# Layer 1's last four row scores in one run over two projection banks and two weighing banks, and six score units of layer 0 ahead of its first weighing

## What was changed

Heads 12 to 15 of layer 1's row scores, which were two runs of two in the `mps` banks, become one run of four: heads 12 and 13 go to the two `ops` banks, heads 14 and 15 to the two `mps` banks. It waits for layer 0's third value tile of batch n and its row maxima to have been read from `ops`; layer 0's weighings 0 and 6, the first into each `ops` bank, wait until VectorE has reduced heads 12 and 13. Score unit 5 of layer 0 goes ahead of the first weighing, and unit 8 behind a half value projection and the transpose of x. Layer 0's queries of batch m go behind half a key projection and layer 1's score unit 3. ScalarE reads the transposed x after exponential 9 instead of 8.

```diff
@@ -251,7 +251,6 @@
         N_KEY_CONST_DMA = 4 + 2
         N_CONST_DMA = 8 + 4 + 1 + 1
-        QUADS = 12
         ROWS1 = tuple(range(8)) + (10, 11, 8, 9) + tuple(range(12, H))
         block = ctx.enter_context(nc.Block())
@@ -281,6 +280,12 @@
         def row_bank(i):
             return mps[0:T, i, 0:S] if i < 2 else sps[0:T, i - 2, 0:S]
+
+        def row_bank1(h):
+
+            if h < 12:
+                return row_bank(h % 4)
+            return ops[0:T, h - 12, 0:S] if h < 14 else mps[0:T, h - 14, 0:S]
         def heads1(g):
@@ -571,7 +576,7 @@
                     pe.wait_ge(max_done[0], (b + 1) * H + H)
                 for h in heads:
                     r = slice(64 * (h % 2), 64 * (h % 2) + 64)
-                    pe.matmul(row_bank(h % 4 if h < QUADS else h % 2), qh1[r, h // 8, h % 8 // 2, :], KA[r, h, 0:S],
+                    pe.matmul(row_bank1(h), qh1[r, h // 8, h % 8 // 2, :], KA[r, h, 0:S],
                               start=True, stop=True, tile_position=(64 * (h % 2), 0)).then_inc(max_full[1], 1)
             def transpose_max1(b):
@@ -613,6 +618,8 @@
                 pe.wait_ge(exp_done[layer], b * 12 + u + 1)
                 p = prob[0:rows, u % NPROB, :]
+                if layer == 0 and u in (0, 6) and b > 0:
+                    pe.wait_ge(max_done[1], b * H - H + 13 + u // 6)
                 if layer == 1 and c == 0 and g >= 2:
                     pe.wait_ge(o_done[1], b * 4 + g - 1)
                 elif layer == 1 and c == 0 and with_layer0:
@@ -666,9 +673,12 @@
                 if half == 1:
                     mm.then_inc(proj_full[i], 1)
-            def late_rows1(first, b):
+            def late_rows1(b, m):
                 if b is not None:
-                    rows1(range(first, first + 2), b)
+                    if m is not None:
+                        taken(pe, "V0.2", m)
+                        pe.wait_ge(max0_read, m + 1)
+                    rows1(range(12, H), b)
             def body(b, n, m, parity):
@@ -706,24 +716,23 @@
                         value_tile1(u, b, 1 - parity, (k,))
                 v1(3, 0)
-                late_rows1(12, b)
+                late_rows1(b, n)
                 s0(2)
                 v1(3, 1)
                 s0(3)
                 v1(4, 0)
                 s0(4)
-                late_rows1(14, b)
+                s0(5)
                 w0(0)
-                s0(5)
                 s0(6)
                 v1(4, 1)
                 if b is not None:
                     transpose_max1(b)
                 s0(7)
-                s0(8)
                 v1(5, 0)
                 if m is not None:
                     transpose_x(0, m)
+                s0(8)
                 s0(9)
                 w0(4)
                 s0(10)
@@ -734,10 +743,10 @@
                 w0(8)
                 s1(2)
+                k1(0, (0,))
+                s1(3)
                 if m is not None:
                     queries0(m)
-                s1(3)
-                k1(0, (0,))
                 s1(4)
                 k1(0, (1,))
                 s1(5)
@@ -964,7 +973,7 @@
                     if u == 6 and b is not None:
                         values1(4, b)
                         row_max1(b)
-                    if u == 8 and m is not None:
+                    if u == 9 and m is not None:
                         transposed_x(0, m)
                     if u == 9 and b is None:
                         split_ctx_hi(m, 1 - parity)
@@ -1131,7 +1140,7 @@
                 dve.wait_ge(max_full[layer], b * H + i + 1)
                 if layer:
                     at = ROWS1[i]
-                    bank = row_bank(at % 4 if i < QUADS else at % 2)
+                    bank = row_bank1(at)
                 else:
                     at, bank = 4 * (i % 4) + i // 4, row_bank(i % 4)
                 nc.vector.tensor_reduce(mx[layer][0:T, at:at + 1], bank, AX.X, ALU.max).then_inc(max_done[layer], 1)
```

## What the kernel has to compute

```python
# layer 0                                   # x (32, 112, 256), context (32, 375, 256)
xn = layer_norm(x, ln_gamma, ln_beta)
q = xn @ bit_quant(Wq).T + bq               # k, v from context in the same way
scores = einsum('bqhd,bkhd->bhqk', q, k) * 16 ** -0.5
out = einsum('bhqk,bkhd->bqhd', softmax(scores), v)
x = x + (out @ bit_quant(Wo).T + bo)
# layer 1
normed = x * rsqrt(mean(square(x)) + 1e-6) * norm_w
q, k, v = split_heads(normed @ wq), split_heads(context @ wk), split_heads(context @ wv)
attn = softmax(einsum('bhqd,bhkd->bhqk', q, k))
x = x + einsum('bhqk,bhkd->bhqd', attn, v) @ wo
```

## Where the time went without the edit

| what | value |
|---|---|
| time, median of 3 (lowest to highest) | 1541.24 us (1540.56 to 1541.49) |
| profiled execution, its time | 1540.73 us |
| profiled execution, its span | 1539.0 us |
| mean granted TensorE clock | 0.989 of full |
| busy: PE, DVE, ACT, POOL | 97%, 69%, 72%, 60% |
| PE's share of the chain that ended last | 94% |
| L926, ACT, one exponential (768 in all) | 538 ns mean |
| L1137, DVE, one row maximum out of mps (576) | 542 ns mean |
| L574, PE, row scores of layer 1: into mps / into sps | 320 / 192 matmuls |

### Profiler output for the unedited kernel

The page is one execution under the profiler, slowest core; times in us unless marked ns, Lnnn a source line. Parts: engine busy times, 40 slices in busy tenths (PEclk is TensorE's granted clock), DMA queues, the critical chain, the costliest instruction groups (busy, mean ns, idle before and its releaser), DMA issues.

```text
span 1539.0 us, 50661 instructions
## 1 busy us (share of the span) xinstructions
PE 1495.2 (97%) x20548; PEld 1063.8 (69%) x20548; DVE 1063.5 (69%) x2787; ACT 1115.6 (72%) x2501; POOL 919.2 (60%) x1036
## 2 busy tenths in 40 slices
PE   4799999999999999999999999999999999999998
PEld 2477667777667777667777667777667776667775
DVE  7776777666777676777666777666777666767653
ACT  4577777777777777777777777777777777777764
POOL 4365656655656655656665656665666655666643
PEclk8799999999999999999999999999999999999999
DMA  5533343332343332343332343332343332343311
GB/s 153 134 68 66 61 80 73 67 71 63 64 80 71 69 71 64 63 80 67 73 71 60 66 80 65 74 72 61 65 80 64 76 71 56 69 81 61 66 26 40
DMA packets 167208, 109.34 MB, mean 71 GB/s; under 512 B 82058, under 2 KB 166146, under 8 KB 166978
## 3 DMA queue, kind: packets, MB, share of 16 engines
q1 hardware_dynamic: 166978, 106.12, 33.8%
HBM read 21.32 MB, written 3.67 MB: 16 GB/s over the span
## 4 chain that ended last, share of the span: by engine, by line
PE 94%; DVE 3%; ACT 1%; issue 1%; DMA 0%; POOL 0%; ACTq 0%; POOLq 0%
PE proj L535 16%; PE proj L521 16%; PE ops L629 12%; PE proj L664 6%; PE sps L600 6%; PE sps L605 6%; PE ops L622 5%; PE proj L547 5%; PE sps L606 5%; PE mps L574 3%; PE mps L469 3%; PE mps L561 3%; PE proj L486 2%; PE sps L574 1%; DVE mx L1137 1%; PE ops L486 1%
## 5 line engine op out<-in xcount | busy, mean ns | idle before, releaser
L1357 POOL TENSOR_TENSOR KA<-k,KA 64x375 f16<-64x375 f32 x512 | 469.7, 917 | 319.8 <-ACT k L869 292.3
L926 ACT ACTIVATE prob<-sps 128x448 f32<-128x448 f32 (+1 forms) x768 | 392.6, 538 | 87.3 <-PE sps L600 55.8
L1137 DVE TENSOR_REDUCE mx<-mps 112x1 f32<-112x375 f32 x576 | 288.4, 542 | 168.4 <-PE mps L574 113.4
L868 ACT ACTIVATE KA<-proj 64x375 f16<-64x375 f32 x512 | 244.3, 477 | 148.2 <-PE proj L521 145.1
L1137 DVE TENSOR_REDUCE mx<-sps 112x1 f32<-112x375 f32 x448 | 222.7, 539 | 19.7 <-PE sps L574 19.7
L629 PE MATMUL ops<-V,prob 128*64 128x65 f32 (+3 forms) x6144 | 199.7, 222 | 0.0
L629 PEld LDWEIGHTS ops<-V,prob 128*64 128x64 f32 (+3 forms) x6144 | 186.5, 130 | 13.9 <-issue 6.3
L605 PE MATMUL sps<-qA,KA 128*128 128x112 f16 x1536 | 191.7, 213 | 2.6 <-ACT prob L926 1.3
L606 PE MATMUL sps<-qB,KB 128*128 128x112 f16 x1536 | 190.6, 213 | 0.0
L605 PEld LDWEIGHTS sps<-qA,KA 128*128 128x128 f16 x1536 | 146.5, 98 | 31.6 <-issue 9.6
L521 PE MATMUL proj<-ctxh,wh 128*128 128x375 f16 x512 | 167.2, 326 | 0.5 <-ACT k L869 0.5
(11 more groups left out here) (136 smaller groups left out, 3155.7 us busy)
## 6 DMA issues: line engine op xcount, KB each, us to landing
KB<-KA SPq DMA_DIRECT2D x64, 384.0 KB, 5.3
qA<-qh SPq DMA_DIRECT2D x128, 112.0 KB, 2.5
K<-kh SPq DMA_DIRECT2D x64, 192.0 KB, 5.1
ctx<-in_ctxT SPq DMA_DIRECT2D x32, 375.0 KB, 6.0
q<-qh SPq DMA_DIRECT2D x64, 112.0 KB, 3.0
KR<-kh SPq DMA_DIRECT2D x128, 48.0 KB, 2.0
K<-kl SPq DMA_DIRECT2D x32, 192.0 KB, 5.4
x<-in_x SPq DMA_DIRECT2D x32, 112.0 KB, 2.2
```

The costliest lines, as they stand in the source:

```text
L868: nc.scalar.activation(KA[r, 2 * t + half, 0:S], bank[r, 0:S], ACT.Copy)
L926: nc.scalar.activation(prob[0:rows, u % NPROB, :], sps[0:rows, u % 2, 0:G], ACT.Exp, scale=SCALE1 if layer else SCALE0).then_inc(exp_done[ ...
L1137: nc.vector.tensor_reduce(mx[layer][0:T, at:at + 1], bank, AX.X, ALU.max).then_inc(max_done[layer], 1)
L1357: nc.gpsimd.tensor_tensor(out, a, hi, ALU.subtract).then_inc(done, 1)
```

## On the chip

Run time went down by 0.71%.

| | before | changed |
|---|---|---|
| time, median (lowest to highest) | 1541.37 us (1540.56 to 1541.97, 4 runs) | 1531.12 us (1528.12 to 1531.92, 4 runs) |
| ratio, 95% interval | | 0.9929 [0.9914, 0.9945] |
| span of the profiled execution | 1539.0 us | 1529.4 us |
| mean granted TensorE clock | 0.989 | 0.992 |
| from layer 0's first output projection to its last, 31 steps | 53.5 to 1485.9: 1432.4 us | 53.9 to 1474.2: 1420.3 us |

The kernel is 10.25 us faster. In the profiled executions 12.1 us are gained over the 31 repeating passes, and 2.5 us are lost again outside them (1539.0 - 1432.4 = 106.6 us before, 1529.4 - 1420.3 = 109.1 us after). Of these 2.5 us, 0.4 us lie ahead of the first output projection and 2.2 us behind the last, to within rounding. A pass of the kernel before repeats every 46.26 us, and not every 48.

The account below looks back on a forecast made before the run. TensorE was taken to bound the kernel, 97% busy and 94% of the chain of waits. The terms 4.3 + 5.8 - 1 = 9.1 us gave 1532.1 us, in a range of 1527.0 to 1539.0 us.

Parts of the forecast that it names:

- The stall: Ahead of layer 0's query projection, TensorE idle 0.22 us each in 26 batches; moving the queries covers it: 5.8 us gained.
- The queries' result: VectorE reads layer 0's query projection only after its second normalising, near 741.4, so the later start passes nothing on.
- The joined rows: Heads 12 to 15 in one run: 0.30 us saved, 0.16 us back, net 0.14 us in 31 batches: 4.3 us gained.
- The near ties on ScalarE: Exponential of unit 3 due before unit 5, transposed x one exponential later: 0.03 us a batch, 1 us lost.
- The strongest opposite way: Unit 5 and layer 1's first unit each wait half an exponential: 16.7 us lost, 1547.8 us; chance of slower 0.05.

## Review

### Why the prediction was right in its sum, and off in its terms

**The main cause of the outcome is one stall, which the moved queries take away.** Before, layer 0's query projection stood 0.25 us in most passes waiting for the low half of the transposed x, which GpSimd could only make behind VectorE's normalising. With the queries moved alone the kernel took 1533.98 us against 1541.07, a ratio of 0.9952 [0.9938, 0.9965]. With TensorE's order left as it was and VectorE making the high half first, the stall went too, and the kernel took 1533.48 us, again a ratio of 0.9952. That is some 7 of the 10.25 us, and by the pass 0.25 of 0.39 us.

**The stall was forecast at 5.8 us and was worth 7.1 by the medians.** The forecast took the idle time that the trace lists, 26 batches. The steps from start to start show the stall in 28 of the 30 passes that have such a step, 6.7 us in all (most at 0.25 us), and the two passes without it were not shorter, as they lost as much a little earlier, where layer 1's first score unit came 0.48 us behind the projection ahead of it and not 0.21. So the steps say some 7.4 us (an estimate, 30 times 0.25 us). The measured interval, 5.4 to 9.6 us, holds this figure and the forecast's both. The forecast has the queries move behind half a key projection, 0.48 us. They also move behind a score unit, 0.40 us more, which it left out; with the queries moved alone they started 0.77 us after the low half was ready (737.69 against 736.92 in the middle pass). The queries' result was forecast not to be wanted sooner, as VectorE is busy till then. That held: in the same run VectorE read it at 739.21, in the same order of work as before and with no wait for it.

**The joined rows were forecast at 4.3 us, and this is the term that was mis-sized.** The steps came out as forecast: 0.30 us less at the weighing, 0.16 us more in the run of four, and with the rows joined alone the middle pass was 46.14 us against 46.26. But that kernel took 1538.76 us against 1541.07, a ratio of 0.9983 [0.9974, 0.9992], so 2.3 us and not 4.3. With the score units reordered as well it was 2.4 us. What is missing was not lost in the passes. In the two profiles with the rows joined and the queries in their old place, the 31 repeating steps took 5.0 and 5.1 us less than before, while the stretch behind the last output projection of layer 0, 53.1 us in the profile before, took 54.2 and 56.4 us. The granted clock was at half there for 3.4 us once in the first and twice in the second, and not at all before. The forecast multiplied the gain of a pass by 31 and put the change of everything outside the passes at nothing. Why the clock fell there stays open.

**Together the edits give about their sum.** 7.1 us and 2.4 us make 9.5; the changed kernel gained 10.25, with an interval of 8.5 to 13.3 us. By the middle pass it is 0.21 and 0.14 us alone and 0.39 us together; of the missing 0.04 us, 0.02 us is that three of the 25 passes with the queries moved alone took 46.09 to 46.30 us, where the others took 46.02 to 46.06 us. That the two edits help each other is not shown.

**The near ties on ScalarE were forecast to cost 1 us and cost nothing net.** The first unit of layer 1 does wait 0.10 us a pass behind a later exponential, but units 10 and 11 of layer 0 no longer wait 0.10 us. The strongest opposite way, two waits of half an exponential (0.27 us each), did not come: the exponential of unit 5 now fills time in which ScalarE had stood idle (0.88 us ahead of the next exponential before, 0.34 us after).

**That the sum came so near is in part luck.** It was 9.1 us against 10.25 measured. The stall gave 1.3 us more than forecast by the medians, the joined rows 2.0 us less, and the ties did not take their 1 us: these errors offset each other.

The Trainium skill, on its page TensorEngine Tiling (Array Packing), under Key Properties, says that a change of tiling mode drains TensorE. The traces agree as far as steps can tell: a score unit on 97 rows takes 0.19 us to the next start where its like follows, and 0.29 us where row scores on 64 rows or a weighing in 32 columns follow. That the drain is the whole of this 0.10 us is not shown, as the weighing also differs in type (float32 behind float16). Joining the pairs takes one such change out of each pass, and 0.14 us.

### What to carry to other kernels

A wait of 0.2 us that a list of waits names without a releaser, and in some passes not at all, can be worth more than a reordering that looks larger: compare the step between starts with the usual step of the same matmul, and multiply by the passes. Then look at what lies outside the passes, as a gain there can be lost again: here 1.1 to 3.3 us were, in four profiles. Ask whether the consumer can be moved behind work that has to be done anyway, or the producer ahead of work that nobody awaits: here both gave the same 7 us, and the second left the bottleneck's program alone. And where small tiles are mixed into large matmuls, count the changes of shape: joining two runs took out one step of 0.30 us and made the other run 0.16 us longer.

### What the runs showed of the hardware

The granted clock fell to half, 1.2 GHz, for one or two stretches of 3.4 us in the last pass, while matmuls still ran, in all four profiles whose 30 other passes have joined rows, and in none of the four without. The stretch from layer 0's last output projection to the end took 54.2 to 56.4 us in the four with and 53.0 to 53.2 us in the four without. In the changed kernel the fall came in the last output projection. Its timeline there:

```profile
1522.91 0.27 PE L671 MATMUL proj<-wh,oh 128*112 128x256 f16 x1
1523.02 0.34 PE L671 MATMUL proj<-wl,oh 128*112 128x256 f16 x1
1523.14 0.42 PE L671 MATMUL proj<-wh,ol 128*112 128x256 f16 x1
1523.36 0.42 PE L671 MATMUL proj<-wh,oh 128*112 128x256 f16 x1
```

The step goes from 0.11 to 0.22 us without any wait at that point; before it TensorE had stood idle by 1.7 us in two waits (0.8 for VectorE, 0.9 for GpSimd), as it also had in the kernel before, whose clock stayed whole. From its first matmul to the last residual it took 4.50 us, against 2.89 us in the changed kernel with the queries put back, where the clock was whole at that place: 1.6 us more. The other 0.6 us of the changed kernel's loss behind the last output projection is that layer 1's first score unit came later, 32.9 us behind that projection against 32.3 us, as the row of maxima landed later. With pairs again in the last pass alone the clock still fell, so the joined rows in that pass are not needed for it. What in the other passes is the cause, or whether four profiles against four is chance, stays open, and so does why the row of maxima is waited for 1.1 us there in one kernel and 2.5 us in another.
